# Layer-0 experts written out tile by tile, weights in halves, and a last expert that holds eight hidden blocks

## The diff under test

In layer 0 there are 39 tiles instead of 40; on every engine but ScalarE they are written out instead of looped, and the tiles from the seventh on have no branch around their matmuls. Three row buffers replace two. The gate-up weights are loaded, split and waited for in halves, so that a product can begin with the first half. The product ekv is made in the layer-0 mixer anyway; it is now stored to DRAM and loaded with the other chunk inputs. The inverse lies in a PSUM bank, the addition that ends the numerator moves from VectorE to GpSimd, VectorE's denominator scans and the first step of the next chunk come behind the low part of the activation, and the ratio is stored by SyncE. In the last expert of layer 1 the output products of eight blocks instead of four are kept back; the second-layer weights of these blocks have places of their own, and VectorE instead of GpSimd makes their low parts. The core of the diff:

```diff
+LATE = 8
+F_LATE = 4 * NGRP - LATE
+C_LATE = NCH - LATE // 2
...
-XRD = 2
+XRD = 3
+NGD = NG - 1
...
+        HK = KD // 2
+        HALVES = (slice(0, HK), slice(HK, KD))
...
+        wch += [at(104 + 4 * i, f"w2h{i}", [P, 1024], F32R) for i in range(2)]
+        wcl += [at(168 + 4 * i, f"w2l{i}", [P, 1024], F32R) for i in range(2)]
...
+        INV = bank[6]
...
+                sp.wait_ge(s_ekv, q + 1)
+                sp.dma_start(ekv_d[q], cA["ekv"][:, p, :]).then_inc(s_kvo[p], 16)
...
-                static_wait(sp, d_lgu, t - 1)
-                sp.dma_start(rgu[p][:, :, :].rearrange("p k f -> p (k f)"),
-                             gu[bass.ds(e, 1)].rearrange("o p f -> (o p) f"), cond=c,
-                             bounds_check="skip_entire_dma").then_inc(d_rgu[p], 16)
+                static_wait(sp, d_lgu, 2 * t - 2)
+                for h in range(2):
+                    sp.dma_start(rgu[p][:, HALVES[h], :].rearrange("p k f -> p (k f)"),
+                                 gu[bass.ds(e, 1)].rearrange("o p f -> (o p) f")[:, half_cols[h]], cond=c,
+                                 bounds_check="skip_entire_dma").then_inc(d_rgu[p][h], 16)
...
+            def load_chunk(q):
+                sp.wait_ge(c_num, q)
+                sp.wait_ge(c_dm, q)
+                for n, src in (("kT", fs_t), ("ek", ek_d), ("df", ekv_d), ("e21", eu_d)):
+                    sp.dma_start(cD[n][:, :], src[q]).then_inc(c_in, 16)
...
+                sp.wait_ge(f_wl1, C_LATE + p + 1)
+                sp.wait_ge(f_wl2v, p + 1)
+                sp.dma_start(wrw[p][:, :], wc[NCH - 2 + p]).then_inc(f_w[p], 16)
...
+                static_wait(pl, s_kvo[p], 16 * (q // 2))
...
+            for t in range(NGD):
+                i, p = divmod(t, 2)
+                cond = 1 <= i <= NQ
+                if p == 0:
+                    if t + 3 < NGD:
+                        gather_d(t + 3)
+                    if t + 1 < NGD:
+                        lo_dn(t + 1, 1)
+                    if t + 4 < NGD:
+                        gather_d(t + 4)
+                    if t >= 1:
+                        scatter_d(t - 1)
+                else:
+                    if cond:
+                        pl.wait_ge(c_nb, i)
+                        g.tensor_tensor(cD["nf"][:, :], cD["nf"][:, :], cD["nb"][:, :], ALU.add).then_inc(c_s1, 1)
+                    scatter_d(t - 1)
+                    if cond:
+                        pl.wait_ge(c_db, i)
+                        g.tensor_tensor(cD["df"][:, :], cD["df"][:, :], cD["db"][:, :], ALU.add).then_inc(c_s2, 1)
+                        pl.wait_ge(c_dd, i)
+                        pl.wait_ge(c_s2, i)
+                        g.tensor_tensor(cD["df"][:, :], cD["df"][:, :], cD["dd"][:, :], ALU.add).then_inc(c_den, 1)
+                    if t + 1 < NGD:
+                        lo_dn(t + 1, 0)
+                    if cond:
+                        g.tensor_tensor(cD["e21"][:, :], cD["dd"][:, :], cD["kT"][:, :], ALU.mult).then_inc(c_dv, 1)
+                        pl.wait_ge(c_dv, i)
+                        pl.wait_ge(c_s1, i)
+                        static_wait(pl, c_rat, i - 1)
+                        g.tensor_tensor(cD["num"][:, :], cD["nf"][:, :], cD["e21"][:, :], ALU.add).then_inc(c_num, 1)
+            scatter_d(NGD - 1)
...
+                if 2 * G + 1 < C_LATE:
+                    lo_w(w2c, f_wh2, f_wl2, 2 * G + 1, 1)
...
+            def hi_gu(t, p, n_in, h):
                 c = act.value_load(chgi[0:1, bass.ds(t, 1)], min_val=0, max_val=1)
-                act.wait_ge(d_rgu[p], 16 * n_in)
-                static_wait(act, d_gu, t - 1)
-                static_wait(act, d_hgu, t)
-                s.activation(tick[0:1, 1:2], tick[0:1, 0:1], ACT.Copy)
+                if h == 0:
+                    static_wait(act, d_gu, t - 1)
+                act.wait_ge(d_rgu[p][h], 16 * n_in)
+                static_wait(act, d_hgu, 2 * t + h)
+                s.activation(tick[0:1, 1 + 9 * h:2 + 9 * h], tick[0:1, 0:1], ACT.Copy)
                 with act.If(c):
                     n = act.value_load(wplace[0:1, bass.ds(t, 1)], min_val=0, max_val=2)
-                    s.activation(place_of(wgu, n), rgu[p][:, :, :], ACT.Copy)
-                s.activation(tick[0:1, 2:3], tick[0:1, 0:1], ACT.Copy).then_inc(d_hgu, 1)
+                    s.activation(place_of(wgu, n)[:, HALVES[h], :], rgu[p][:, HALVES[h], :], ACT.Copy)
+                s.activation(tick[0:1, 2 + 9 * h:3 + 9 * h], tick[0:1, 0:1], ACT.Copy).then_inc(d_hgu, 1)
...
+            def tile_d(i, p, turn, first=False, ahead=2):
+                t = 2 * i + p
+                if ahead >= 1:
+                    hi_x(t + 1, 1 - p)
+                act.wait_ge(d_gu, t + 1)
+                s.activation(ga[:, :], GP[:, :], ACT.Gelu).then_inc(d_gelu, 1)
+                if ahead >= 2:
+                    hi_gu(t + 2, p, i + 2, 0)
+                if not first:
+                    store_y(t - 1, 1 - p)
+                act.wait_ge(d_ta, t + 1)
+                s.activation(ath[p][:, :, :], quad(TA), ACT.Copy).then_inc(d_ah, 1)
+                if p == 0 and turn:
+                    act.wait_ge(c_tr, i - 2)
+                    s.activation(rtb, quad(TRD), ACT.Copy).then_inc(c_rt, 1)
+                if ahead >= 2:
+                    hi_gu(t + 2, p, i + 2, 1)
+                if ahead >= 1:
+                    hi_dn(t + 1, 1 - p, i + 1 + p)
...
+            def hidden(t, p, n):
+                pe.wait_ge(d_xl, t + 1)
+                pe.wait_ge(d_lgu, 2 * t + 1)
+                terms = list(products(p, xth, xtl, place_of(wgu, n), place_of(wgu, n + 1), (GP, UP), F0))
+                half = len(terms) // 2
+                with some_rows(t):
+                    for o, a, w, start, stop in terms[:half]:
                         m.matmul(o, a, w, start=start, stop=stop, skip_group_check=True)
+                    pe.wait_ge(d_lgu, 2 * t + 2)
+                    for o, a, w, start, stop in terms[half:-2]:
+                        m.matmul(o, a, w, start=start, stop=stop, skip_group_check=True)
+                pe.wait_ge(d_lgu, 2 * t + 2)
+                for o, a, w, start, stop in terms[-2:]:
                     last = m.matmul(o, a, w, start=start, stop=stop, skip_group_check=True)
+                last.then_inc(d_gu, 1)
...
+            def some_rows(t):
+                if t >= NGD - 2 * S // P:
+                    return nullcontext()
+                return pe.If(pe.value_load(vali[0:1, bass.ds(t, 1)], min_val=0, max_val=1))
+            here = place_now(0)
+            for t in range(NGD):
+                i, p = divmod(t, 2)
+                if t + 1 < NGD:
+                    turn_x(t + 1, (t + 1) % XRD, (t + 1) // XRD + 1)
+                hidden(t, p, here)
+                if t >= 1:
+                    down(t - 1, 1 - p, last_tile)
+                last_tile = here
+                if t + 1 < NGD:
+                    here = place_now(t + 1)
                 turn_act(t)
+                if p == 0 and 0 <= i - 3 < NQ:
                     pe.wait_ge(c_rat, i - 2)
                     turn_rows(TRD, lambda j: cD["rat"][:, j * P:(j + 1) * P]).then_inc(c_tr, 1)
+            down(NGD - 1, (NGD - 1) % 2, last_tile)
...
+                pe.wait_ge(f_wl2v, 2)
+                pe.wait_ge(f_hl, 2 * (F_LATE + 3))
+                rows(0, 0, 0, 3)
+                pe.wait_ge(f_wl2v, LATE // 2)
+                pe.wait_ge(f_hl, 8 * NGRP)
                 with pe.If(five):
...
-                    rows(j, j * P).then_inc(f_y, 1)
+                    rows(j, j * P, 3 if j == 0 else 0).then_inc(f_y, 1)
...
+            for q in range(1, LATE):
+                if q % 2 == 0:
+                    pe.wait_ge(f_wl1, C_LATE + q // 2 + 1)
                 hidden_last(q, *now)
...
-            def num(q):
-                dve.wait_ge(c_s1, q + 1)
-                static_wait(dve, c_rat, q)
-                v.tensor_tensor(cD["num"][:, :], cD["nf"][:, :], cD["e21"][:, :], ALU.add).then_inc(c_num, 1)
             def bound(q):
                 dve.wait_ge(c_den, q + 1)
-                v.tensor_scalar(cD["inv"][:, :], cD["dd"][:, :], 1e-8, None, ALU.max).then_inc(c_dm, 1)
+                static_wait(dve, c_rat, q)
+                v.tensor_scalar(INV[:, :], cD["df"][:, :], 1e-8, None, ALU.max).then_inc(c_dm, 1)
             def inverse(q):
                 dve.wait_ge(c_dm, q + 1)
-                v.reciprocal(cD["inv"][:, :], cD["inv"][:, :]).then_inc(c_inv, 1)
+                v.reciprocal(INV[:, :], INV[:, :]).then_inc(c_inv, 1)
             def ratio1(q):
                 dve.wait_ge(c_inv, q + 1)
-                static_wait(dve, c_tr, q)
-                v.scalar_tensor_tensor(cD["rat"][:, :], cD["num"][:, :], -1.0, cD["inv"][:, :],
+                dve.wait_ge(c_num, q + 1)
+                static_wait(dve, c_out, 16 * q)
+                v.scalar_tensor_tensor(cD["rat"][:, :], cD["num"][:, :], -1.0, INV[:, :],
```

(228 more changed lines are left out.)

101 lines of the change are left out of this document (26 added, 75 removed).

## The program it belongs to

```python
# mixer (fs is both k and v; decay, u per channel; the decay also per sequence)
ek = exp(min(fs, 30)); ekv = ek * fs; euk = exp(min(u + fs, 30))
nf, df = forward scans  a = a * decay + ekv,  b = b * decay + ek
nb, db = the same scans backward
num = nf + nb - ekv + euk * fs
den = df + db - ek + euk
h = sigmoid(x) * num / max(den, 1e-8) * (0.8 + 0.2 * tf)
# layer 0: top-2 of 8 experts, no capacity
gate, up = split(h @ gate_up[e])            # 512 -> 2 x 512
x = x + sum over the two experts of w_e * ((gelu(gate) * up) @ down[e])
# layer 1: top-2 of 8 experts, at most 640 tokens for each
x = x + sum over the two experts of p_e * (relu(h @ w1[e]) @ w2[e])   # 512 -> 2048 -> 512
```

## Where the time went without the edit

| what | value |
|---|---|
| median of 3 runs | 1456.89 us (1453.55 to 1456.95) |
| the profiled execution itself | 1449.12 us |
| its span in the trace | 1447.2 us |
| PE busy (TensorE matmuls) | 1274.8 us, 88% |
| POOL busy (GpSimd) | 823.7 us, 57% |
| DVE busy (VectorE) | 666.5 us, 46% |
| ACT busy (ScalarE) | 562.8 us, 39% |
| mean DMA rate | 132 GB/s |
| store of a 256 KB chunk of exponentials (`ek_d`), issue to landing | 2.6 us |

### Profiler output for the unedited kernel

One profiled execution on the slowest core, in us unless ns is written; L12 is line 12 of the kernel. 1 busy time (PEld: TensorE's weight loads), 2 busy tenths in 40 slices (PEclk: granted clock), 3 DMA queues, 4 the chain that ended last, 5 costly groups with the idle time before them and its releaser, 6 DMA issues.

```text
span 1447.2 us, 21881 instructions
## 1 busy us (share of the span) xinstructions
PE 1274.8 (88%) x6017; PEld 1019.2 (70%) x6018; DVE 666.5 (46%) x1186; ACT 562.8 (39%) x1029; POOL 823.7 (57%) x589
## 2 busy tenths in 40 slices
PE   3998279998988989577999999999899999999893
PEld 1444257787777767347998998887778878788782
DVE  4999668888888884262112113122131221312220
ACT  6654433434343444352223224334343333433441
POOL 6986546676767765134335534646665465564562
PEclk9999589999999999787999999999999999999996
DMA  7453434545546564853213422534445253352432
GB/s 241 161 178 121 162 82 103 170 110 178 148 135 189 174 176 124 242 208 120 83 62 105 115 87 83 142 111 126 123 143 135 88 146 118 109 153 87 110 102 36
DMA packets 67897, 191.26 MB, mean 132 GB/s; under 512 B 10928, under 2 KB 19120, under 8 KB 57520
## 3 DMA queue, kind: packets, MB, share of 16 engines
q1 hardware_dynamic: 47600, 143.86, 29.1%
q0 software_dynamic: 17920, 42.28, 15.1%
q10 hardware_dynamic: 2304, 4.20, 0.8%
HBM read 253.34 MB, written 47.06 MB: 208 GB/s over the span
## 4 chain that ended last, share of the span: by engine, by line
PE 55%; DMA 11%; POOL 11%; issue 11%; DVE 6%; ACT 3%; DVEq 2%; ACTq 1%; SPq 1%; POOLq 0%
PE bank L1216 21%; PE bank L1286 20%; PE bank L1135 9%; DMA out<-yo,idx 5%; DMA rgu<-gu 4%; PE bank L1012 3%; DMA out<-yb,idx 2%; POOL wcl L696 2%; POOL A_ek L545 1%; POOL A_e L551 1%; POOL A_ekv L548 1%; POOL wdn L645 1%; PE bank L1137 1%; POOL A_t L561 1%; DMA eu_d<-A_e 1%
## 5 line engine op out<-in xcount | busy, mean ns | idle before, releaser
L696 POOL TENSOR_TENSOR wcl<-wrw,wch 128x1024 fp32r<-128x1024 f32 x128 | 321.0, 2519 | 317.4 <-ACT wch L936 317.2
L1745 DVE SCALAR_TENSOR_TENSOR htl<-bank,hth 128x512 fp32r<-128x512 f32 (+1 forms) x256 | 130.8, 552 | 514.7 <-ACT hth L969 514.7
L969 ACT ACTIVATE hth<-bank 128x512 fp32r<-128x512 f32 (+1 forms) x256 | 111.7, 489 | 440.3 <-PE bank L1216 431.4
L1216 PE MATMUL bank<-XTh,wch 128*128 128x384 f32 (+2 forms) x640 | 227.3, 355 | 15.8 <-POOL wcl L696 9.8
L1216 PE MATMUL bank<-XTh,wcl 128*128 128x384 f32 (+2 forms) x640 | 223.9, 350 | 0.0
L1216 PE MATMUL bank<-XTl,wch 128*128 128x384 f32 (+2 forms) x640 | 223.3, 349 | 0.0
L1286 PE MATMUL bank<-wch,hth 128*128 128x512 f32 x500 | 197.2, 394 | 7.4 <-DVE bank L1767 4.4
L1286 PE MATMUL bank<-wch,htl 128*128 128x512 f32 x500 | 196.1, 392 | 0.0
L1286 PE MATMUL bank<-wcl,hth 128*128 128x512 f32 x500 | 196.0, 392 | 0.0
L1135 PE MATMUL bank<-wgu,xth 128*128 x592 | 172.5, 414 | 16.5 <-issue 8.7
L1216 PEld LDWEIGHTS bank<-XTh,wch 128*128 128x128 f32 x640 | 121.9, 190 | 35.4 <-issue 21.4
(11 more groups left out here) (243 smaller groups left out, 2039.3 us busy)
## 6 DMA issues: line engine op xcount, KB each, us to landing
rgu<-gu SPq DMA_DIRECT2D x42, 2048.0 KB
wrw<-wc SPq DMA_DIRECT2D x64, 1024.0 KB, 4.8
rdn<-dn SPq DMA_DIRECT2D x41, 1024.0 KB
A_kT<-fs_t SPq DMA_DIRECT2D x16, 256.0 KB, 3.4
sgT<-x_t SPq DMA_DIRECT2D x4, 1024.0 KB, 7.1
ek_d<-A_ek SPq DMA_DIRECT2D x16, 256.0 KB, 2.6
eu_d<-A_e SPq DMA_DIRECT2D x16, 256.0 KB, 2.9
hbuf<-h_rows SPq DMA_DIRECT2D x4, 1024.0 KB, 9.8
```

The lines of the kernel that those rows point to most:

```text
L696: g.tensor_tensor(half_of(wcl, p), half_of(wrw, p), half_of(wch, p).bitcast(F32), ALU.subtract)\
L969: s.activation(hth[p][:, c:c + n], banks[h][:, 0:n], ACT.Relu).then_inc(f_hh, 1)
L1216: last = m.matmul(bank_[:, 0:n], w1c(w, wp)[:, k, sub * P:(sub + 1) * P], a[:, xp, k, c:c + n], start=(k == 0 and i == 0), stop=(k == KD - ...
L1745: v.scalar_tensor_tensor(htl[p][:, c:c + n], banks[h][:, 0:n], 0.0, hth[p][:, c:c + n].bitcast(F32), ALU.max, ALU.subtract).then_inc(f_hl, 1)
```

## On the chip

Run time stayed within half a per cent, up by 0.32%.

The change made the kernel slightly slower: 1455.49 us (median of 20 runs, 1451.77 to 1458.47) against 1450.07 us before (20 runs, 1443.46 to 1456.95). The ratio of the means is 1.0032, with a 95% interval from 1.0017 to 1.0046. The prediction was 1425 us, within 1402 to 1450. It took its 33 us off the 1456.89 us of three runs; that start lies 6.8 us above the median of twenty, which makes the forecast a little too high, and does not explain why the time rose.

What follows compares the result with a forecast made beforehand. TensorE was taken as nearly full in the layer-0 expert stage, with only short waits left. The terms 6 + 8 + 12 + 7 + 3 - 3 = 33 us off gave 1425 us, from 1402 to 1450.

Steps and rivals of the forecast that it cites:

- halve VectorE's waits: Layer-0 expert stage: weights in halves, three row buffers and moved scans take half of 24.3 us of VectorE waits, 12 us off.
- which has room: Numerator addition moved from VectorE to GpSimd, said to have room for it; no cost entered in the sum.
- Dropping an empty tile: Layer-0 expert stage: an empty row tile costs 5.97 us although it multiplies almost nothing; one fewer gives about 6 us.
- The branches: Layer-0 hidden products: written-out tiles without a branch from tile 7 on remove most of 8.7 us of unexplained waits, 8 us.
- The added stores in the first stage: First stage: 16 more stores of 256 KB, which its GpSimd work must wait for, lose about 3 us, an estimate.
- Shorter stalls: Layer-0 expert changes: three slow matmul groups of 0.9 us at each of seven, 19 us; shorter stalls save 7 us.
- Holding eight blocks in the last expert: Tail: last hidden block comes forward, products behind it double, serial scatters stay; a gain of 3 us allowed.
- The prediction's case for a slower kernel: Last expert's weight preparation starves TensorE, slow tail matmuls add 16 us, stores cost 10 us; about 1469 us; slower 0.10.

## Afterwards

### Why the prediction was wrong

**The main cause.** The change made the preparation of the layer-1 ratio, one chunk for each pair of layer-0 tiles, a tight round between SyncE, VectorE and GpSimd. The next chunk's inputs can be loaded only when GpSimd, last in its step, has added the numerator of the chunk before, and VectorE wants them already in the very next tile. VectorE then waited 40.9 us for these loads, GpSimd 76.5 us for VectorE's scan, and GpSimd's gathers of rows, which stand behind that wait in its order, came late: TensorE waited 25.5 us for rows instead of 5.7 us, and the 37 full tiles took 409.0 us instead of 396.0 us. This is shown: with one of GpSimd's two gathers moved ahead of the wait the kernel took 1444.47 us, with the scan's input loaded early into a buffer of its own 1446.28 us, and with both 1430.25 us, against 1455.49 us for the change as it was and 1450.07 us before; with both edits the change is thus 19.8 us faster than the kernel before. All transfers of the change were still in these kernels, so their mere traffic is not the main cause; how much the fourth load lengthens the round was not tried.

**The step that failed** was that reordering VectorE and moving the numerator to GpSimd would halve VectorE's waits and cost nothing, "which has room". That looks at GpSimd's busy time (57%) and not at what stands behind its waits. GpSimd with all its room still ran its instructions in order, and the order of loads, scans and sums was not followed round from one chunk to the next. In one round between changes of expert it was 19.2 us from numerator to numerator, where two tiles without waits took 18.3 us, and in the next, with a change, 26.3 us, with nothing to make it up. The 24.3 us of TensorE's waits for VectorE were to be halved, 12 us off. Measured, they are 24.4 us: the 7.8 us for the low gate-up weights are gone, but the wait for the activation went from 16.5 to 18.1 us and 6.3 us for its low part are new. The 19.8 us more for rows, which the sum did not hold at all, came on top.

**What held.** Dropping an empty tile was put at 6 us; the stretch of empty tiles before the first full product became 7.0 us shorter. The branches were put at 8 us; TensorE's waits without a cause at the hidden products, 8.7 us, are gone, though 4.2 us now stand at the down products, each time until 0.2 us after GpSimd's low down weights were ready (1.8 us before). The added stores in the first stage were put at a loss of 3 us; the stage ended 2.4 us later in the trace (172.2 against 169.8 us), but in the three kernels with one or both of these edits, which leave the stage as the change has it, the same event came between 170.3 and 173.7 us. So the loss lies somewhere between 0.5 and 4 us, and no run shows it by itself.

**What did not come.** Shorter stalls were to save 7 us of 19 us of slow matmuls, put at three slow groups of four at each of seven changes of expert. The trace of before holds less: after its first full tile ten groups of four hidden matmuls are slow, at four of the seven changes, and take 6.4 us more than the usual 1.1 to 1.2 us each. In the changed kernel there are ten again, with 7.0 us. The mean granted clock in the second half of the full tiles was 0.92 (400 to 598 us), against 0.97 before (400 to 590 us), with TensorE busy 85% of these stretches against 90%; that the new waits lowered the clock fits this and was not tried by itself. After a wait of 4.03 us for the activation the first four hidden matmuls took 2.05 us, at a granted clock of 0.50 (344.2 to 345.6 us), the lower level of 1.2 GHz, where four at 2.4 GHz took 1.18 us. Holding eight blocks in the last expert was to give 3 us and gave 0.7 us in the traces. GpSimd makes the last low weights too slowly for blocks that follow without output products between them (7.3 us of waits in the tail, 1.5 us before), and the scatters behind them still follow one by one every 5.4 us. The prediction's case for a slower kernel named that starvation, but not the round of the chunk, which did the harm.

Two more things were read but not isolated. GpSimd's addition of 128 x 512 took 1.27 us at the least and 1.29 us in the median, but 3.45 us at 342.10 us, when VectorE began a subtraction of 128 x 2048 from two inputs (342.13 us, 2.27 us long). The Trainium skill, "Perfetto Trace Analysis", section "Optimizing Scalar/DVE Operations", says that GpSimd and VectorE share a read port, so that moving work between these two might not help; this row agrees. And the gathers landed after 6.1 us in the median instead of 4.2 us, perhaps because two were now issued close together; with one of them moved ahead of the wait it was 5.4 us. How much of the loss is due to the numerator's move alone, and how much to the scans' new place, was not tried separately. With both edits a third wait of the same round was left: VectorE waited 36.1 us for GpSimd's denominator, 28.8 us in the change as it was and not at all before, and 13.5 of the 15.9 us that TensorE still waited for the low activation came 4.8 us behind one of these waits.

### What to carry to other kernels

When work is moved between engines, follow each reused buffer once round, from the last reader through the load to the first user, and compare that round with the time of the iterations it spans; a round that cost no wait before can become the limit although no engine is busier (VectorE's busy share went from 46% to 44%, GpSimd's from 57% to 56%). On an engine that works in order, issue the transfers that others need ahead of waits that have nothing to do with them: one gather moved so was worth 11 us here. And gains whose terms were right (7 us of empty tiles, 8 us of low weights) can be eaten whole by one new wait, so a removed wait counts only when the engine that caused it has been checked for its next one.

### What the runs showed of the hardware

Putting the inverse into PSUM did not make VectorE's work shorter: the bound took 0.69 us with its result in PSUM (300.03 us) against 0.43 us in SBUF (314.87 us), and the reciprocal took 3.37 us against 3.35 us.
